# A two-layer depthwise convolution: where TensorE sums the statistics of x over the partitions

## What was changed

`sums1` is issued after all four channels of conv 2, where it was issued between the third and the fourth. In the steps without a conv 2 its place is the same as before. The wait of `copied` in the one chunk that has it stays in front of the fourth channel.

```diff
                 n = t - 5
-                if not real(n):
-                    sums1(t, at)
                 if real(n):
...
                     for ch in range(CC):
-                        if ch == CC - 1:
-                            sums1(t, at)
-                            if n == NCH - CONV2:
-                                copied(t, at)
+                        if ch == CC - 1 and n == NCH - CONV2:
+                            copied(t, at)
                         band = BAND2[0:KW, half, c * CC + ch, :].rearrange("p (m j) -> p j m", m=BL)
...
                     last.then_inc(conv2_done, 1)
+                sums1(t, at)
                 sums2(t, at)
```

## What the kernel has to compute

```python
def _gn(v, G=32, eps=1e-5):
    g = v.reshape(B_, G, C_ // G, H_, W_)
    m = jnp.mean(g, axis=(2, 3, 4), keepdims=True)
    s = jnp.var(g, axis=(2, 3, 4), keepdims=True)
    return ((g - m) / jnp.sqrt(s + eps)).reshape(v.shape)

def reference(x, L0_conv_k, L1_conv_weight):
    x = x + dwconv3x3(_gn(x), L0_conv_k)                  # padding 1
    w = (weight + rot90(weight) + rot180 + rot270) * 0.25
    x = x + dwconv7x7(_gn(x), w)                          # padding 3
    return x
```

## Where the time went without the edit

| | us |
|---|---|
| time, median of 3 runs (lowest to highest) | 3067.88 (3066.88 to 3068.84) |
| the profiled execution's own time | 3072.41 |
| its span | 3070.6 |
| TensorE matmul busy | 2858.3 (93%) |
| VectorE busy | 2793.0 (91%) |
| GpSimd busy | 2176.3 (71%) |
| ScalarE busy | 2166.6 (71%) |
| mean granted TensorE clock | 0.973 of full speed |

### One profiled run, no edit

One profiled execution on the slowest core, in us unless ns is written; L12 is line 12 of the kernel. 1 busy time (PEld: TensorE's weight loads), 2 busy tenths in 40 slices (PEclk: granted clock), 3 DMA queues, 4 the chain that ended last, 5 costly groups with the idle time before them and its releaser, 6 DMA issues.

```text
span 3070.6 us, 76368 instructions
## 1 busy us (share of the span) xinstructions
PE 2858.3 (93%) x28676; PEld 1824.7 (59%) x28676; DVE 2793.0 (91%) x5244; ACT 2166.6 (71%) x3969; POOL 2176.3 (71%) x2322
## 2 busy tenths in 40 slices
PE   4789999999999999999999999999999999999996
PEld 2456666666666656666666666666666656666663
DVE  6769999999999999999999999999999989999985
ACT  4757777777777777767777777777777767777771
POOL 5657677677677677777777767767777767777773
PEclk9889999999999999999999999999999999999997
DMA  8998988888888888888888888888888888888866
GB/s 240 235 246 241 239 239 231 237 236 235 238 234 236 231 223 236 239 228 233 240 235 236 238 233 237 233 232 238 235 237 228 241 224 236 231 235 234 238 166 177
DMA packets 966560, 712.44 MB, mean 232 GB/s; under 512 B 102958, under 2 KB 904750, under 8 KB 966126
## 3 DMA queue, kind: packets, MB, share of 16 engines
q1 hardware_dynamic: 511534, 383.52, 46.4%
q10 hardware_dynamic: 405504, 201.38, 22.5%
q0 software_dynamic: 49152, 122.65, 16.1%
HBM read 259.73 MB, written 220.81 MB: 156 GB/s over the span
## 4 chain that ended last, share of the span: by engine, by line
DVE 47%; PE 22%; POOL 13%; ACT 6%; DMA 5%; issue 4%; SPq 2%; ACTq 1%; DVEq 0%; POOLq 0%
PE PS L750 13%; POOL H L653 12%; DVE X L493 12%; DVE BN L485 9%; DVE X L457 9%; PE PS L783 8%; DVE BT L516 7%; DMA BT<-H 5%; DVE H L473 4%; ACT Z L546 4%; DVE MSQ L504 1%; DVE MQ L506 1%; SPq L246 1%; ACT H L563 1%; DVE TMP L428 1%
## 5 line engine op out<-in xcount | busy, mean ns | idle before, releaser
L750 PE MATMUL PS<-H,BAND 128*128 128x512 f16 x6912 | 1569.4, 386 | 19.6 <-POOL H L675 9.8
L750 PEld LDWEIGHTS PS<-H,BAND 128*128 128x128 f16 x6912 | 1018.6, 150 | 551.2 <-issue 106.4
L783 PE MATMUL PS<-BT,BAND 118*32 118x512 f16 x21504 | 1273.6, 393 | 54.1 <-DMA BT<-H 23.6
L675 POOL TENSOR_TENSOR H<-Z,H 128x512 f16<-128x512 f32 x768 | 833.0, 1095 | 360.6 <-ACT Z L566 356.2
L783 PEld LDWEIGHTS PS<-BT,BAND 118*32 118x32 f16 x21504 | 776.5, 132 | 500.7 <-issue 165.3
L653 POOL TENSOR_SCALAR H<-X,RB 128x512 f16<-128x512 f32 x768 | 915.8, 1201 | 219.0 <-DVE RB L447 197.4
L589 ACT ACTIVATE DUMP<-X 128x512 bf16<-128x512 f32 x768 | 475.9, 621 | 546.1 <-DVE X L493 434.3
L563 ACT ACTIVATE H<-X,RB 128x512 f16<-128x512 f32 x768 | 617.9, 805 | 78.3 <-DVE H L473 76.1
L566 ACT ACTIVATE Z<-X,RB 128x512 f32<-128x512 f32 x768 | 616.4, 803 | 0.0
L667 POOL DMA_DIRECT2D BT<-H x768 | 403.1, 530 | 286.7 <-PE PS L783 194.4
L516 DVE COPY BT<-BT 39x4256 f16<-39x4256 f16 x384 | 555.1, 1446 | 54.1 <-DMA BT<-H 42.7
(11 more groups left out here) (48 smaller groups left out, 367.6 us busy)
## 6 DMA issues: line engine op xcount, KB each, us to landing
X<-in_x SPq DMA_DIRECT2D x768, 256.0 KB, 4.5
out_y<-X ACTq DMA_DIRECT2D x768, 256.0 KB, 5.5
BT<-H POOLq DMA_DIRECT2D x384, 162.1 KB, 4.9
BT<-H POOLq DMA_DIRECT2D x384, 149.6 KB, 5.1
BT<-H SPq DMA_DIRECT2D x576, 99.8 KB
BT<-H SPq DMA_DIRECT2D x384, 62.3 KB
BT<-H SPq DMA_DIRECT2D x192, 83.1 KB
rows<-v_all SPq DMA_DIRECT2D x8, 1638.0 KB, 13.7
```

What stands on the lines that cost most here:

```text
L675: g.tensor_tensor(part(H1, n, 1, img, O1, P1), Z[:, img, :].rearrange("p (c w) -> p c w", c=CC), part(H1, n, 0, img, O1, P1), ALU.subtract ...
L750: last = mm(PA[:, ch, :], band[:, j, ws, :], data[:, :, O1 - 1 + j:O1 - 1 + j + W], start=k == 0, stop=k == 3 * K1 - 1)
L783: last = mm(banks2(n)[b * BL:(b + 1) * BL, ch, :], band[:, j, :], rows, start=j == 0, stop=j == K2 - 1, tile_position=(0, b * BL))
```

## Expected

Prediction: TensorE and VectorE walk in step, so a unit on TensorE's path gains only until VectorE's work ends last. About 25 units x 0.68 us = 17 us, nothing for other units or gathers, giving 3052 us, range 3034 to 3067.

## On the chip

Run time went down by 0.61%.

The changed kernel took 3051.4 us (median, 3048.11 to 3054.02), the kernel before 3068.36 us (3066.88 to 3076.12) on the same chip: a ratio of 0.9939, 95% interval 0.9919 to 0.9959. The profiled execution took 3052.82 us, its span is 3051.0 us, and the mean granted TensorE clock is 0.985 of full speed in place of 0.973. That clock is the row to look at first.

A forecast was written before the change was run, and what follows sets the result against it.

The forecast's parts named there:

- The bound of the gain: Units on TensorE's path: each can lose only 46.48 - 45.80 = 0.68 us before VectorE's own work ends last.
- The number of units: Units on TensorE's path: about 25, from conv 1's 13% of the chain (about 400 us); 25 x 0.68 = 17 us.
- The wait before: TensorE in front of conv 2's last channel, waiting for MQ: 120.2 us over 62 waits, 1.94 us each.
- What TensorE's path consists of: From MQ through the sum and conv 2's last channel on TensorE; the channel takes out 1.75 us, or 3.05 us.
- The earlier gathers: Gathers behind conv 2 can start earlier because conv 2 ends earlier in that step; nothing counted for it.
- The way to a slower time: TensorE reaches the sum after MQ, delaying VectorE's statistics: 28 us, 3096 us; slower by over 0.2%: 0.13.

## Afterwards

### Why the prediction was right in its size and incomplete in its cause

**The main cause.** The kernel gained 17 us because TensorE's path from the sum of x through the matmuls behind it no longer ends last. Before, it ended last where two things met: the granted clock fell to 0.50 behind the wait for MQ, and a channel of conv 2 still stood behind the sum. A unit here is the time from one sum to the next, and the counts are over the 58 units from the sixth sum to the 64th of a profiled execution. Before, the clock fell at 23 of the 58 sums, all of them behind waits of 1.94 to 2.78 us; the last channel took up to 3.1 us in place of 1.75, and the unit 46.49 us in place of 45.80 (medians). The chain of waits went through the sum on TensorE in 20 units, and all 20 had a fall. In 21 of the units with a fall, and in none without, VectorE then stood 0.76 to 0.80 us for TensorE's next sum, that of the second layer's statistics, behind the following conv 2. After the change there is no fall at a sum, the chain goes that way in none, and VectorE's waits for the second layer's sum went from 16.3 to 3.0 us in the 58 units.

With the order of before kept and about half of the wait filled with 16 more matmuls the falls went to one, and the kernel took 3055.26 us, a ratio of 0.9949 (interval 0.9933 to 0.9965) to the kernel before, 3070.24 us beside it; the change gave 3051.4 against 3068.36 us, 0.9939 (interval 0.9919 to 0.9959).

**The bound of the gain: held.** The prediction said that a unit can lose only the difference between TensorE's and VectorE's path, 0.68 us, not the whole 1.75 us of the channel. The medians differ by 46.49 - 45.80 = 0.69 us before, and after the change a unit is 45.70 us. The chain goes through VectorE; conv 1's share of it fell from 13% to 3%.

**The number of units: somewhat too high, and the sum right in part by luck.** It said about 25 units, read from conv 1's share of the chain; the records show 23 with a fall and 20 on TensorE's path. Of the 404 us of conv 1 in the chain 320 lie in these 20 units and the rest lies before the sixth sum and behind the last, which the reading counted as units. With the medians 20 x 0.69 is 13.8 us, and the 58 units became 2677.7 - 2663.2 = 14.5 us shorter; the other 5.1 of the 19.6 us between the two profiled spans lie ahead of them and behind them, where the prediction counted nothing apart. The 14.5 us hold five units of the changed kernel that take 47 to 50 us, against three of the kernel before. In the longest, VectorE stood 4.13 us before a halo copy until a gather had landed.

**The wait before: a mean of two kinds.** The prediction took the wait for MQ as 1.94 us each. Over the 58 units it was 1.94 to 2.78 us at 31 sums and 0.68 to 1.42 us at 27, less than the channel takes at either clock; the total that was divided also holds one wait of 12.6 us.

**What TensorE's path consists of: missed.** The prediction took a unit on TensorE's path to be long because the last channel stands between MQ and conv 1, and gave its price as "1.75 us, or the 3.05 us that the chain shows", without asking why the same 28 matmuls have two prices. The two prices are two clocks, and the difference decides. In a unit with the fall it was 887.34 - 861.17 = 26.17 us from the sum's start to the start of VectorE's addition of the second conv 1's result, and VectorE's own path to the same addition in a neighbouring unit took 840.98 - 815.36 = 25.62 us. At full clock the sum and the channel would bring the 26.17 to about 26.17 - (0.60 - 0.32) - (3.05 - 1.68) = 24.5 us, an estimate, in which 0.32 and 1.68 us are how far the same starts lie apart in units without a fall (medians). So the channel's place costs nothing by itself: eight units of the kernel before had the full wait and no fall, and their median was 45.64 us. The step that failed is the one that took the channel alone, at 1.75 us or at 3.05 us, as what made TensorE's path the longer one; it became so only with the fall on top.

**Either half of the change is enough.** Without the fall, the channel may stand behind the sum (the filled wait, 3055.26 us). Without the channel, the fall may stay: with conv 2's last channel left out in the steps that hold a sum the clock still fell at 20 of 58 sums, conv 1 took 9.63 us in place of 8.03, a unit was 45.76 us with a fall and 45.75 without (medians), and the kernel took 3044.47 us, with less work to do. The loss needed both. From the sum's start to the end of conv 1, TensorE took 11.66 us with both, 10.08 us with the channel alone and 9.94 us with the fall alone (medians), and only the first lay on the chain, in 20 of its 23 units. The change removed both at once: the channel fills the wait, and what stands behind the sum is short.

**The earlier gathers: not needed for the gain.** The prediction counted nothing for them. Conv 2's earlier end took GpSimd's wait for it from 194.4 to 37.8 us. With the wait filled, conv 2 ended behind the sum as before, GpSimd waited 168.7 us, and the gain was there all the same. Whether the earlier gathers cost something is open: within the 58 units VectorE waited 21.6 us for gathers before and 26.4 us with the filled wait, but 42.7 us after the change and 37.2 us with the channel left out, where conv 2 ends earlier, each in one execution. That could be why the changed kernel has five long units; it was not tested.

**The way to a slower time: TensorE came later at some sums, and it cost nothing.** The prediction feared that TensorE would come to the sum later than MQ. At 41 of the 58 sums TensorE still waits for MQ, and the sum starts 0.05 us behind MQ's end. At the other 17 it does come later, 0.16 to 0.26 us behind MQ's end and once 1.93 us. VectorE needs the sum only after its two halo copies, 2.56 us together in the longest unit, and over the 58 units it never waits for this sum.

The Trainium skill's page "TensorE: Matmul & The Clock Gate" tells, in its section "A second HAM failure mode: psum-queue depth-cycling", of a kernel that cycles through PSUM banks and in which TensorE idles briefly and often between groups of matmuls, so that its clock goes to and fro between its two levels. The trace here agrees on the clock, with 23 falls at 58 sums, though TensorE waits for VectorE here; and it shows that a fall has a price only where its matmuls end last.

### What to carry to other kernels

When one instruction group has two durations in the chain of waits (here 28 matmuls at 1.75 and at about 3.1 us), look at the granted clock of both places before taking either as the price: the slower one may be the price of the wait in front of it. A wait of TensorE that costs nothing itself can still lower the clock of the matmuls right behind it, and that has a price where these matmuls end last. Then move independent matmuls from behind the wait into it: here that shortened the path, and no fall was left at the wait. And a shorter path gains only up to the next one: 1.75 us of channel gave 0.7 us, in about 20 of 58 units.

### What the runs showed of the hardware that was not expected

- With TensorE busy 93% of the span, its clock still fell to 0.50 behind waits of 1.94 to 2.78 us, at 23 of 31 such sums, and another sum with the same wait could keep 1.00.
- 16 matmuls (1.10 us) in the wait took the falls from 23 to one, so 66 us more work on an engine that is 93% busy made the kernel faster by 0.5%.
- A fall cost TensorE about the same wherever it landed: with the channel behind the sum, the stretch from the sum's start to the end of conv 1 went from 10.08 to 11.66 us, and with the channel left out from 8.27 to 9.94 us (medians).
